# A two-layer attention and expert kernel: ScalarE's first copy moved to the start, idle matmuls on a one-column tile, and a new order of the first matmuls

## The edit

The zero tile for the idle matmuls gets one column instead of 512, and the idle matmuls read it broadcast. ScalarE makes its first copy, which depends only on that tile, directly after it has issued the load of the constants. GpSimd does the two products of norm weights after the first root instead of before it. On TensorE the idle matmuls before the first scores become seven, then the turned context, then two (before: one of 256 columns and ten of 512, then the turned context). The four first scores stand together, with three idle matmuls behind them instead of four before the fourth. The idle matmuls write to bank `up[1]` instead of `sc[3]`.

```diff
-        idle = sb("idle", [128, 512], bf16)
+        idle = sb("idle", [128, 1], bf16)
...
             exponent()
             zeros()
+            rsqrt('P', 0)
             key_weights()
-            rsqrt('P', 0)
...
-                copy(warm[:, :], idle[:, 0:1]).then_inc(warmed, 1)
+                copy(warm[:, :], idle[:, :]).then_inc(warmed, 1)
...
             load_consts()
+            early_copy()
             pair_keys(0, 0)
...
             keep_hidden(1, 1)
-            early_copy()
             turned(x2T, x2T_out, x2T_kept, 1)
...
-                    mm(out[:, 0:columns], idle[:, 0:128], idle[:, 0:columns], start=True, stop=True)
+                    mm(out[:, 0:columns], idle[:, :].to_broadcast([128, 128]), idle[:, :].to_broadcast([128, columns]),
+                       start=True, stop=True)
...
-            keep_busy(1, sc[3], 256)
-            keep_busy(10, sc[3])
+            keep_busy(7, up[1])
             turn_context(0)
+            keep_busy(2, up[1])
             score_pair(0, 0, 0)
             score_pair(0, 0, 1)
             score_pair(0, 0, 2)
-            keep_busy(4, sc[3])
             score_pair(0, 0, 3)
+            keep_busy(3, up[1])
             score_pair(0, 1, 0)
```

## The program it belongs to

```python
x = x + _L0_xattn_ref(_layernorm(x, axis=-1), ctx_2048, ctx_2048)
x = x + _L0_ffn_ref(_layernorm(x, axis=-1), gate, expert_bias, w1, w2, w3, ...)
x = x + _L1_xattn_ref(_layernorm(x, axis=-1), ctx_2048, ...)
x = x + _L1_ffn_ref(_layernorm(x, axis=-1), weight, scale_weight, bias)

# the first layer: 8 heads, cut along the 128 tokens into 16 rows each
qh = q.reshape(b * h, d // h, m)      # q: the normed x, 128 x 256
kh = k.reshape(b * h, d // h, -1)     # k and v: the context, 128 x 256
vh = v.reshape(b * h, c // h, -1)
qk = jnp.einsum('bdm,bdn->bmn', qh, kh) * scale
sm = jax.nn.softmax(qk, axis=-1)
ret = jnp.einsum('bmn,bcn->bcm', sm, vh)
```

## The kernel as it stood

| | before |
|---|---|
| median of 3 runs | 76.08 us (75.61 to 81.61) |
| the profiled execution, its own time | 75.81 us |
| its span, slowest core | 74.0 us (cores 72.1 to 74.0) |
| granted TensorE clock, mean by core | 0.988 to 1.000 |
| busy: TensorE | 64.1 us (87%) |
| busy: VectorE | 51.2 us (69%) |
| busy: ScalarE | 34.9 us (47%) |
| busy: GpSimd | 17.4 us (23%) |
| idle matmuls (line 877), x15 | 5.7 us busy |
| transfers of x and context (`xc`), x4 | 3.4 us from issue to landing, median |
| transfer of the constants | 2.8 us from issue to landing |

### Profiler output for the unedited kernel

How to read it: one execution, slowest core, us unless ns; L and a number is a source line. 1 busy time by engine, 2 the same in 40 slices (tenths; PEclk the granted TensorE clock), 3 DMA queues, 4 the chain that set the end, 5 groups by cost and what they waited for, 6 DMA issues and landing times. The chain is left out here.

```text
span 74.0 us, 1983 instructions; the slowest of 8 cores (72.1 to 74.0 us)
## 1 busy us (share of the span) xinstructions
PE 64.1 (87%) x753; PEld 41.4 (56%) x755; DVE 51.2 (69%) x148; ACT 34.9 (47%) x96; POOL 17.4 (23%) x47
## 2 busy tenths in 40 slices
PE   3999949999967975999998999799989999899450
PEld 1333236466536753954745777476669778677130
DVE  4654998837744352588999999958971799487720
ACT  0097034738321959239049489951377407620200
POOL 6154850000000021000058433125230000061420
PEclk9999999999999999999999999999999999999999
DMA  0921769999997850000000000000000000000022
GB/s 2 226 72 32 137 107 202 153 175 171 256 287 283 251 162 11 9 4 0 4 0 0 0 0 0 0 9 0 0 0 4 9 0 0 0 9 0 0 71 71
DMA packets 2457, 5.02 MB, mean 68 GB/s; under 512 B 528, under 2 KB 1424, under 8 KB 2448
## 3 DMA queue, kind: packets, MB, share of 16 engines
q1 hardware_dynamic: 1872, 3.29, 14.5%
q0 software_dynamic: 432, 1.57, 13.4%
q10 hardware_dynamic: 144, 0.04, 0.4%
HBM read 6.21 MB, written 0.26 MB: 87 GB/s over the span
## 5 line engine op out<-in xcount | busy, mean ns | idle before, releaser
L877 PE MATMUL sc<-idle 128*128 128x512 bf16 (+1 forms) x15 | 5.7, 551 | 1.3 <-DVE idle L588 1.3
L641 DVE TENSOR_REDUCE nmax<-sc 128x2 f32<-128x512 f32 x8 | 5.1, 685 | 2.3 <-PE sc L944 2.1
L454 ACT ACTIVATE probs<-sc 128x512 f32<-128x512 f32 x9 | 4.7, 605 | 4.2 <-PE sc L970 4.2
L308 POOL TENSOR_SCALAR veM<-mvM 128x1 f32<-128x1 f32 x2 | 0.4, 188 | 25.5 <-DVE mvM L580 25.5
L961 PE MATMUL sc<-xnP,k_pair 32*128 32x128 f32 x72 | 4.2, 284 | 1.1 <-issue 1.1
L733 DVE TENSOR_REDUCE nmax<-sc 128x4 f32<-128x512 f32 x6 | 3.8, 685 | 1.9 <-PE sc L1100 1.9
L944 PE MATMUL sc<-k_pair,xnP 32*128 32x512 f32 x16 | 4.9, 626 | 0.0
L961 PEld LDWEIGHTS sc<-xnP,k_pair 32*128 32x128 f32 x72 | 3.5, 186 | 2.1 <-issue 1.8
L990 PE MATMUL gen<-probs,val 128*32 128x128 f32 x128 | 4.3, 275 | 0.0
L877 PEld LDWEIGHTS sc<-idle 128*128 128x128 bf16 x15 | 1.8, 131 | 4.5 <-issue 3.0
L990 PEld LDWEIGHTS gen<-probs,val 128*32 128x32 f32 x128 | 3.3, 109 | 1.1 <-issue 1.0
(11 more groups left out here) (186 smaller groups left out, 167.2 us busy)
## 6 DMA issues: line engine op xcount, KB each, us to landing
w<-in_w POOLq DMA_DIRECT2D x3, 512.0 KB, 8.7
qof<-in_qof SPq DMA_DIRECT2D x1, 768.0 KB, 10.4
xc<-in_xc SPq DMA_DIRECT2D x4, 128.0 KB, 3.4
kvw<-in_kvw SPq DMA_DIRECT2D x1, 512.0 KB, 11.3
rows<-in_rows SPq DMA_DIRECT2D x1, 512.0 KB, 5.4
small<-in_small SPq DMA_DIRECT2D x1, 264.0 KB, 2.6
rows<-in_rows SPq DMA_DIRECT2D x1, 256.0 KB, 11.2
out_y<-probs SPq DMA_DIRECT2D x2, 128.0 KB, 1.7
```

The costliest lines, as they stand in the source:

```text
L454: nc.scalar.activation(probs0[b][:, PAIR * g:PAIR * g + PAIR, :, j * 128:(j + 1) * 128], again_banks[b][j][g][:, :].rearrange("n (p i m) - ...
L641: V.tensor_reduce(nmax0[b][:, j, PAIR * g:PAIR * g + PAIR], score_banks[b][j][g][:, :].rearrange("m (p n) -> m p n", p=PAIR), AX.X, ALU.ma ...
L877: mm(out[:, 0:columns], idle[:, 0:128], idle[:, 0:columns], start=True, stop=True)
```

## Timing with the edit

Change in run time: +3.2%.

The changed kernel took 78.50 us (median of 4 runs, 77.72 to 78.76) against 76.10 us for the kernel before; the ratio is 1.0319, 95% interval 1.0215 to 1.0423. It was measured twice more, unaltered: 75.56 us (10 runs, 74.44 to 77.75), ratio 0.9898 (0.9851 to 0.9946), and 75.33 us (10 runs, 74.77 to 78.06), ratio 0.9934 (0.9893 to 0.9976). The ratios leave out runs that lie well above the fastest of their own kernel; in the first measurement all four runs held a core with a low clock, so none stood out and none was left out, while in the later two the slowest ones were. The median of all 24 runs of the changed kernel is 75.73 us. So 78.50 is the time on record, and it is not the usual time of this kernel.

The account below looks back on a forecast made before the run. It took keys, normalised x and TensorE's queue, the last to arrive, to bound the first scores, then four reductions. Of 0.5 us gained there it counted 0.4, leaving about 0.1 for order, and forecast 75.5 us, range 74.8 to 76.3.

Parts of the forecast that it names:

- The step that failed: Middle of the kernel: no TensorE wait on a weight transfer, so most of the 0.5 us gained should reach the end.
- The table load: Start, ScalarE: the load runs during the wait for the constants; keys end near 5.0 to 5.5 us instead of 5.85.
- The first scores: Start, TensorE: its queue came last; with fewer idle matmuls the scores start near 5.6 us instead of 6.10, 0.5 gained.
- The weight products behind the root: Start, GpSimd: the norm's step at 4.20 us moves up by about 0.1, and normalised x is ready near 5.4.
- The fourth score: Behind the first scores: it joins the first three; the reductions did not wait for it, so no gain was counted.
- without a gap: After the first scores: four reductions were taken to run back to back, 2.72 us in all.
- The way to the other side: Start: late context, TensorE idle, scores at the lower clock take about twice 1.13 us; end near 77.3; slower by over 2%: 0.06.
- The range: Whole kernel: 74.8 to 76.3 us around 75.5; within 2% 0.86, faster by over 2% 0.08, slower 0.06.

## Review

### Why the prediction was wrong

The prediction was 75.5 us, 74.8 to 76.3, with a chance of 0.86 for staying within 2%; the time on record is 78.50 against 76.10, 3.2% slower. Two later measurements of the same kernel, 75.56 and 75.33, lie in the range. The loss in the first is real, and a trace shows where it arises; why all four of its runs had it isn't known, and it may be bad luck.

- *The main cause.* In the traced run of the first measurement, on one core, TensorE reached the gate of the experts before the down weights of the shared expert had landed. The gate doesn't use them; they only share a semaphore with the gate's own weights. TensorE stood still for 2.13 us, its granted clock fell to 0.50 (the 1.2 GHz level) until about 36 us, and the core ended at 76.8 us where the seven others ended by 73.5. The kernel's time is that of its slowest core. From the gate to the end that core needed 46.5 us, and 43.8 before the change: 2.7 us behind the wait, more than the 2.13 of the wait itself. With those weights made late by issuing them last on their queue the changed kernel took 78.81 us with the wait at the gate and 76.04 us without it (medians of five and four runs). The three other runs of the first measurement weren't traced; each had a core at a mean clock of 0.955 to 0.965 and a span of 75.9 to 76.9 us, as the traced one had 0.956 and 76.8.
- *The step that failed* was: "No PE wait on a weight transfer shows in the middle of the kernel, so most of the 0.5 should reach the end". The absence of a wait was read as a free path. What should have been read is the margin of each wait that is already met. In the kernel before, the weights landed at 27.65 on core 7 and the gate began at 28.58: 0.9 us, and 0.88 on the tightest core. On core 2, whose page was read, it was 3.6 us (26.59 and 30.21). The change moved the gate forward by about 1.2 us in the median of cores (29.49 to 28.32, the waiting core left out), while the landing spreads from 25.7 to 30.15 over the profiles of the changed kernel. On the core that waited, the landing did more than the change: TensorE came 0.43 us earlier than before (28.15 for 28.58), the weights 2.50 us later (30.15 for 27.65), and with the old arrival it would have waited as well. Whether the change had a part in that late landing no run shows. With the gate's wait taken out of the kernel before, the weights once landed 0.09 us after the gate had begun, so the margin could run out before the change too.
- *The table load* was predicted to move under the wait for the inputs, with the keys ready at 5.0 to 5.5; they were ready at 4.78 on core 7. Right in kind, on the safe side in size.
- *The first scores* were predicted to move from 6.10 to 5.6, because TensorE's queue of idle matmuls came last. The median of cores moved from 6.06 to 5.45: the size was right, the wait only on some cores. In the kernel before, on cores 0, 1, 3 and 5 the scores waited for the keys; in the changed one they waited for the normalised x on seven of eight. The weight products behind the root were to give 0.1, which can't be told apart here: the root's first step came at 3.98 on core 0 and 4.24 on core 7, by when x landed.
- *"The fourth score … was not what the reductions waited for"* was wrong. In the kernel before, the reductions of one core start at 7.26, about 7.86 and 8.46, then 9.30, just after the end of the fourth score at 9.25; four took 2.72 us, and 2.48 in the changed kernel. The "without a gap" came from a merged row. On core 1 of the kernel before the timeline shows the wait by itself:

```profile
9.70 0.69 DVE L641 TENSOR_REDUCE nmax<-sc 128x2 f32<-128x512 f32 x1 [0.34 <-PE gen L944]
```

The start was therefore worth 0.93 us by the cast behind the four reductions (10.14 to 9.21 in the median of cores), not 0.5. With the gate's wait taken away the changed kernel took 74.78 us, ratio 0.985 (0.977 to 0.993), 1.15 us under the kernel before of the same session, where the prediction counted 0.4 for the start. (The sum as written, 76.1 less 0.4, gives 75.7; the 75.5 forecast is 0.2 lower.) With TensorE's old order put back as well, 75.79 us remained, ratio 0.994.

- *The way to the other side* named in the prediction, first scores at the lower clock after TensorE has stood still for a late context, 77.3 us, is not what happened in the measured run. Half of it was seen: on one core each of two other profiled kernels the first eight score matmuls took 2.42 us where 1.47 is usual. But there was no standstill for the context ahead of them; on both cores it was turned directly behind the seven idle matmuls.
- *The range* had no room for a wait that is met on some cores and not on others. Of 24 runs of the changed kernel 11 had a core with a mean clock under 0.98, of 46 of the kernel before 7; in kernels with the new start, or part of it, and no such wait at the gate it was 3 of 19, and in the kernel before without that wait 3 of 10, so not every one of these counts points the same way. The first measurement had such a core in all four runs and the later ones in 7 of 20. At that later share four out of four would come up in one or two measurements of a hundred (an estimate, 0.35 to the fourth power), so either it was bad luck or something else differed; that is open. The landing of the weights varies, and no run shows what makes it late. Nor is every such core the gate's: one, in a kernel whose gate didn't wait, had a gap of 0.55 us behind the gate that the profile puts down to no wait, and another had its lower clock only at 55.5 to 59 us, far behind the gate.

The Trainium skill, page "TensorE: Matmul & The Clock Gate", section "HAM oscillation — how this bites in real kernels", tells of a kernel whose waits for transfers let the array's clock fall, so that the next piece of work starts at the lower rate. The trace agrees: the fall follows the 2.13 us wait for a transfer, and the matmuls behind it take 1.94 us where 1.08 is usual. The waits that the page tells of lasted some 3 to 5 us each; here shorter ones were followed by the fall, 0.59, 1.30 and 2.13 us, and some others, 0.88 and 0.99 us, were not.

The Trainium skill's page "DMA: Bandwidth & Descriptors", section "Rules for kernel authors", advises to dedicate one semaphore to a transfer and, to overlap it with compute, to wait on it late. With the shared expert's weights issued last, this case's price for a shared semaphore is 78.81 against 76.04 us.

### What to carry to other kernels

Before an early stage is made faster, list every wait behind it that is already met, on all cores, with its margin: the landing of the transfer against the start of the one that waits. Set beside the margin not only the gain but also how far the landing itself moves from run to run: here the smallest margin was 0.9 us, the gate came 1.2 us earlier, and one landing was 2.5 us later than the same core's before. On TensorE a short standstill can cost more behind it (2.7 us) than in it (2.13). Look at what a semaphore's count really includes: here a gate waited for weights that are used 10 us later, only because three transfers counted on one semaphore. And with eight cores a rare wait isn't rare: a share of 7.8% of cores touched 11 runs of 24. Four runs can then mislead: the median of the first four was 78.50 us, that of all 24 is 75.73.

### What the runs showed of the hardware

How long a standstill must be for the clock to fall wasn't the same each time. After a wait of 0.59 us one core went to 0.50 and back to full after about 3 us, with a span 1.8 us over the next longest. Waits of 0.88 and 0.99 us on two cores of another run showed 1.00 in all stretches until 40 us, and so did one of 0.57. After 1.30 and 2.13 us it fell, for 6 to 7 us. After 1.74 us, the longest but one, the next 32 matmuls still ran at full speed (1.08 us), and the clock was low from about 32 to 35.5 us. And it can fall without a standstill: on the core with the wait of 0.99 us it was at 0.50 from 56 to 58 us, with no idle time of TensorE over 0.25 us in the 5 us before. What decides it no run shows.

A slow TensorE isn't always visible in the granted clock. On core 2 of the changed kernel with late weights and no wait, the first scores took

```profile
4.53 1.06 PE L878 MATMUL up<-idle 128*128 128x512 bf16 x2
5.80 2.42 PE L946 MATMUL sc<-k_pair,xnP 32*128 32x512 f32 x8 [0.21 <-DVE xnP L585]
8.15 1.46 PE L878 MATMUL up<-idle 128*128 128x512 bf16 x3
```

2.42 us for eight matmuls that take 1.47 on most cores, and three idle ones 1.46 that take 0.83. It came to its gate at 30.94, 2.2 us after its neighbour with 28.74. In the kernel with idle matmuls before the gate one core did the same. On both the stretches show a granted clock of 1.00 all along. At the start, read the durations.
